# Half of the first job's products between the last groups of W's blocks, in both passes

## The edit

In each pass the first job's seven products for h = 0 are put between the groups 4 to 7: products 0 and 1 behind group 4, 2 and 3 behind group 5, 4 and 5 behind group 6, and 6 behind group 7. Its products for h = 1 follow. Groups 1 and 3 write the banks a0, b0, c0, d0 and the others a1, b1, c1, d1, so that groups 4 to 7 all use one set. Evictions, adds and the start of the running sum follow the new order. The accumulator's load of job 0 is issued ahead of its second transposes. In the second pass the four bias adds of the first job come behind all of its products' adds.

```diff
+            def bank_of(q, n):
+                return banks["abcd"[n] + ("0" if q % 8 in (1, 3) else "1")]
+            def order(job):
+                if job % B == 0:
+                    return [(i, h) for h in range(2) for i in range(NP)]
+                return [(i, h) for i in range(NP) for h in range(2)]
...
# SyncE
-                        if p and r == oi:
+                        if job == B:
+                            sp.wait_ge(s_bias, 4)
+                        elif p and r == oi:
                             sp.wait_ge(s_bias, 4 * b + 3 + r)
...
                     turn_x(0)
-                    turn_y(0)
-                    load_xh(1)
                     sp.wait_ge(s_unit, 24)
                     for at in AREAS:
                         load_acc(0, at)
+                    turn_y(0)
+                    load_xh(1)
...
# GpSimd
+                    def first_job(p):
+                        job = B * p
+                        for q in range(8 * p, 8 * p + 8):
+                            for n in range(4):
+                                t_low(q, n)
...
+                            if q % 8 in (5, 6, 7):
+                                add_run(job, 2 * (q % 8 - 5), (0,))
+                        add_run(job, 6, (0,))
+                        add_run(job, 0, (1,))
+                        first_sums(job + 1)
+                        second_sum(job + 1)
+                        add_run(job, 2, (1,))
+                        last_sum(job + 1)
+                        add_run(job, 4, (1,))
+                        add_run(job, 6, (1,))
...
+                    first_job(1)
                     pool.wait_ge(s_bias_in, 16)
                     nc.gpsimd.tensor_scalar(biasg[:, :], biasg[:, :], tg[:, 1:2], None, ALU.mult).then_inc(s_biasg, 1)
                     pool.wait_ge(s_biasg, 1)
-                    for job in range(B, JOBS):
+                    for at in ((0, 1), (1, 0), (0, 0), (1, 1)):
+                        add_bias(B, *at)
+                    for job in range(B + 1, JOBS):
...
# ScalarE
+                            if q % 8 == 4:
+                                start_run(B * p, 0)
...
# VectorE
                             for i in AT.get(q, ()):
                                 u_low(0, i)
+                            for i in {5: (1,), 6: (2, 3), 7: (4, 5)}.get(q % 8, ()):
+                                evict(B * p, i, 0)
                         for b in range(B):
                             job = B * p + b
-                            for k in range(EV):
-                                evict(job, k)
-                                if job + 1 < JOBS:
-                                    prepare(job + 1, k)
+                            for k, (i, h) in enumerate(order(job)):
+                                if b > 0 or k >= NP - 1:
+                                    evict(job, i, h)
+                                if b > 0:
+                                    if job + 1 < JOBS:
+                                        prepare(job + 1, k)
+                                elif k >= NP - 1:
+                                    prepare(job + 1, k - 4)
...
# TensorE
-                            if q >= 2:
-                                pe.wait_ge(s_wlo, 3 * (q - 1))
-                            if q in (8, 9):
-                                pe.wait_ge(s_ev, ev_of(B - 1, q - 3, 1))
+                            if q % 8 >= 2:
+                                pe.wait_ge(s_wlo, 3 * (8 * p + (0, 0, 1, 2, 3, 5, 6, 7)[q % 8]))
                             for n in range(4):
+                                if q == 8:
+                                    pe.wait_ge(s_ev, ev_of(B - 1, (4, 5, 6, 6)[n], 1))
                                 unit(q, n)
+                            for i in {4: (0, 1), 5: (2, 3), 6: (4, 5), 7: (6,)}.get(q % 8, ()):
+                                product(B * p, i, 0)
                         for b in range(B):
-                            for k in range(EV):
-                                product(B * p + b, k // 2, k % 2)
+                            for i, h in order(B * p + b):
+                                if b > 0 or h == 1:
+                                    product(B * p + b, i, h)
```

More of the change, by code:

```diff
@@ L901, in flamingo_kernel @@
                      for name in ("a0", "a1", "b0", "b1", "c0", "c1", "d0", "d1")}
-            SETS = (("a0", "a1", "b0", "b1"), ("c0", "c1", "d0", "d1"))
+            def bank_of(q, n):
[4 more added lines that the diff above has]
+                return [(i, h) for i in range(NP) for h in range(2)]
             s_unit = sem("s_unit")
@@ L936, in ev_of, with prod_of @@
             def ev_of(job, i, h):
+                if job % B == 0:
+                    return EV * job + NP * h + {1: 1, 2: 2, 3: 4, 4: 5, 5: 6, 6: 7}[i]
                 return EV * job + {1: 1 + h, 2: 3 + h, 3: 6 + 2 * h, 4: 9 + h, 5: 11 + h, 6: 13 + h}[i]
+            def prod_of(job, i, h):
+                return EV * job + order(job).index((i, h)) + 1
             def add_of(job, i, h):
+                if job % B == 0:
+                    return 8 * job + 4 * h + i // 2 + 1
                 return 8 * job + i + h + 1
@@ L1079, in last_sum, with add_run @@
                                                 ).then_inc(s_sum, 1)
-                    def add_run(job, i):
+                    def add_run(job, i, hs=(0, 1)):
                         r, oi = CHAIN[i]
-                        for h in range(2):
+                        for h in hs:
                             if i == 0:
@@ L1089, in add_run @@
                                 pool.wait_ge(s_acc_in[job % 2][2 * r + oi], 16 * (job // 2 + 1))
-                            if h == 0 and job >= B and i in (2, 6):
+                            if h == 0 and job > B and i in (2, 6):
                                 pool.wait_ge(s_bias, 4 * (job - B) + {2: 1, 6: 2}[i])
@@ L1096, in add_bias @@
                         pool.wait_ge(s_acc_in[job % 2][2 * r + oi], 16 * (job // 2 + 1))
+                        if job == B:
+                            pool.wait_ge(s_ev, ev_of(job, 6, 1))
+                            pool.wait_ge(s_add, add_of(job, 6, 1))
                         if (r, oi) == (0, 0):
@@ L1103, in add_bias @@
                                                 ALU.add).then_inc(s_bias, 1)
[L1105 to L1116, removed]
+                    def first_job(p):
[3 more added lines that the diff above has]
+                                t_low(q, n)
+                            if q == 0:
+                                rstd2_of(B - 1)
+                            if q == 1:
+                                first_sums(0)
+                            if q == 2:
+                                second_sum(0)
+                            if q == 3:
+                                last_sum(0)
+                            if q % 8 in (5, 6, 7):
[8 more added lines that the diff above has]
+                        add_run(job, 6, (1,))
+                    first_job(0)
+                    for job in range(1, B):
                         add_run(job, 0)
@@ L1123, in _ @@
                         add_run(job, 6)
-                    for q in range(8, 16):
-                        for n in range(4):
-                            t_low(q, n)
+                    first_job(1)
                     pool.wait_ge(s_bias_in, 16)
@@ L1151, in w_copy @@
                             act.wait_ge(s_tmp, 4 * (q - 2) + 2)
-                        nc.scalar.activation(tmp[:, 5 + q % 2, :], banks[SETS[q % 2][0]][:, :], ACT.Copy,
+                        nc.scalar.activation(tmp[:, 5 + q % 2, :], bank_of(q, 0)[:, :], ACT.Copy,
                                              scale=fscale[:, 0:1]).then_inc(s_sb12, 1)
@@ L1157, in b_high @@
                         act.wait_ge(s_unit, 4 * q + unit)
-                        nc.scalar.activation(wc[:, i, 0, k, CH * h:CH * (h + 1)], banks[SETS[q % 2][bank]][:, :],
+                        nc.scalar.activation(wc[:, i, 0, k, CH * h:CH * (h + 1)], bank_of(q, bank)[:, :],
                                              ACT.Copy, scale=fscale[:, 0:1]).then_inc(s_whi, 1)
@@ L1191, in start_run @@
                     def start_run(job, h):
-                        act.wait_ge(s_prod, EV * job + h + 1)
+                        act.wait_ge(s_prod, prod_of(job, 0, h))
                         if job > 0:
@@ L1206, in _ @@
                             for h in range(2):
-                                start_run(job, h)
+                                if b > 0 or h == 1:
+                                    start_run(job, h)
                             if job + 1 < JOBS:
@@ L1230, in t_make @@
                         nc.vector.scalar_tensor_tensor(
-                            out=tmp[:, s, :], in0=banks[SETS[q % 2][bank]][:, :], scalar=fscale[:, 0:1], in1=sub,
+                            out=tmp[:, s, :], in0=bank_of(q, bank)[:, :], scalar=fscale[:, 0:1], in1=sub,
```

(12 more changed lines are left out.)

## What the kernel has to compute

```python
def ffn(x, lora_A, lora_B, W, bias, lora_weights):
    h = jnp.einsum('bsd,nrd->nbsr', x, lora_A)
    lora_out = jnp.einsum('nbsr,nor->bso', h, lora_B * coef)     # coef = 2 * lora_weights
    return jnp.einsum('bsd,od->bso', x, W) + bias + lora_out
...
x = x + jnp.tanh(g_xattn[0]) * xattn(layernorm(x), ctx_1024, Wq, Wk, Wv, Wskip)
x = x + jnp.tanh(g_ffn[0]) * ffn(layernorm(x), lora_A, lora_B, W, bias, lora_weights)
```

## Where the time went without the edit

| | before |
|---|---|
| profiled execution | 2247.47 us |
| its span | 2245.7 us |
| mean granted TensorE clock | 0.988 |
| TensorE (PE) matmuls | 2182.8 us, 97% |
| VectorE (DVE) | 1525.2 us, 68% |
| ScalarE (ACT) | 903.2 us, 40% |
| GpSimd (POOL) | 971.6 us, 43% |
| PE idle between 975 and 1035 us (first pass, W's blocks) | 10.66 us of 60 |
| PE idle between 1595 and 1640 us (second pass, the first groups) | 2.36 us of 45 |

### Profiler output for the unedited kernel

How to read it: one execution, slowest core, us unless ns; L and a number is a source line. 1 busy time by engine, 2 the same in 40 slices (tenths; PEclk the granted TensorE clock), 3 DMA queues, 4 the chain that set the end, 5 groups by cost and what they waited for, 6 DMA issues and landing times.

```text
span 2245.7 us, 28467 instructions
## 1 busy us (share of the span) xinstructions
PE 2182.8 (97%) x10208; PEld 1016.9 (45%) x10208; DVE 1525.2 (68%) x2701; ACT 903.2 (40%) x1589; POOL 971.6 (43%) x714
## 2 busy tenths in 40 slices
PE   5999999999999989889999999999999999999999
PEld 2444444444444444344444444444454444444444
DVE  6888888888888878677455454545566656565653
ACT  4767777777667757544111111111251111111110
POOL 1122222222222212136445454445478777677775
PEclk7999999999999999999999999999999999999999
DMA  5677777777777795856786767686748676766763
GB/s 161 158 178 170 175 177 174 173 176 176 178 174 174 190 180 138 183 154 175 214 203 186 205 191 201 184 221 168 230 153 225 182 222 164 218 177 206 196 191 99
DMA packets 624812, 409.77 MB, mean 182 GB/s; under 512 B 524832, under 2 KB 542240, under 8 KB 624416
## 3 DMA queue, kind: packets, MB, share of 16 engines
q1 hardware_dynamic: 620064, 391.18, 67.6%
q10 hardware_dynamic: 4608, 16.78, 2.9%
HBM read 181.41 MB, written 100.66 MB: 126 GB/s over the span
## 4 chain that ended last, share of the span: by engine, by line
PE 53%; DVE 1%; ACT 1%; issue 1%; DMA 0%; POOL 0%; POOLq 0%; DVEq 0%; ACTq 0%
PE ps_b L1366 5%; PE ps_b L1364 5%; PE ps_b L1365 5%; PE ps_a L1364 5%; PE ps_c L1366 5%; PE ps_c L1364 5%; PE ps_a L1366 5%; PE ps_c L1365 5%; PE ps_a L1365 5%; PE ps_d L1364 2%; PE ps_d L1366 2%; PE ps_d L1365 2%; DVE uc L1230 1%; PE ps_a L1341 0%; DMA xr<-in_L_ffn_W 0%
## 5 line engine op out<-in xcount | busy, mean ns | idle before, releaser
L1093 POOL TENSOR_TENSOR xr<-xr,run 128x512 f32<-128x512 f32 x256 | 354.3, 1394 | 318.6 <-DVE run L1285 239.0
L361 POOL TENSOR_TENSOR ul<-u,uh 128x512 f16<-128x512 f32 x128 | 157.6, 1235 | 643.3 <-ACT uh L424 543.9
L761 PE MATMUL ps_s<-pt,vh 128*128 128x512 f16 x1024 | 308.6, 383 | 19.0 <-issue 18.8
L1189 ACT ACTIVATE un<-u32n 128x512 f16<-128x512 f32 x192 | 115.4, 625 | 503.6 <-DVE u32n L1269 215.8
L1274 DVE TENSOR_TENSOR un<-u32n,un 128x512 f16<-128x512 f32 x192 | 247.0, 1304 | 39.4 <-ACT un L1189 35.2
L443 ACT ACTIVATE pf<-ps_e,nbias,e_scale 128x512 f32<-128x512 f32 x256 | 198.6, 776 | 140.1 <-DVE nbias L587 140.0
L1299 DVE SCALAR_TENSOR_TENSOR xr<-ps_b,a_ffn,xr 128x512 f32<-128x512 f32 x64 | 48.0, 750 | 281.4 <-PE ps_b L1366 264.6
L604 DVE SCALAR_TENSOR_TENSOR pn<-pf,rinv,pn 128x512 f16<-128x512 f32 x256 | 180.9, 748 | 76.1 <-ACT pn L453 72.1
L453 ACT ACTIVATE pn<-pf,rinv 128x512 f16<-128x512 f32 x256 | 170.8, 714 | 127.4 <-DVE rinv L598 109.5
L1195 ACT ACTIVATE run<-ps_a,a_ffn 128x512 f32<-128x512 f32 x64 | 43.7, 686 | 422.8 <-PE ps_a L1366 414.9
L761 PE MATMUL ps_e<-gh,uh 128*128 128x512 f16 x512 | 195.1, 381 | 6.3 <-POOL ul L361 6.3
(11 more groups left out here) (169 smaller groups left out, 4109.9 us busy)
## 6 DMA issues: line engine op xcount, KB each, us to landing
xb<-in_x SPq DMA_DIRECT2D x64, 512.0 KB, 5.5
x_scratch<-xb SPq DMA_DIRECT2D x64, 512.0 KB, 4.4
u32n<-x_scratch SPq DMA_DIRECT2D x32, 1024.0 KB, 7.2
xr<-x_scratch SPq DMA_DIRECT2D x64, 512.0 KB, 6.6
acc_scratch<-xr SPq DMA_DIRECT2D x64, 512.0 KB, 5.8
xr<-acc_scratch SPq DMA_DIRECT2D x64, 512.0 KB, 6.7
out<-xr SPq DMA_DIRECT2D x64, 512.0 KB, 4.9
wscan<-in_L_ffn_W ACTq DMA_DIRECT2D x32, 512.0 KB, 4.1
```

The costliest lines, as they stand in the source:

```text
L361: nc.gpsimd.tensor_tensor(ul[:, ct, cols], u32[:, ct, :], uh[:, ct, cols], ALU.subtract).then_inc(s_ul, 1)
L761: ins = nc.tensor.matmul(dst, lhs, rhs, start=first and n == 0, stop=last and n == len(ops) - 1)
L1093: nc.gpsimd.tensor_tensor(o, o, run[:, h, :], ALU.add).then_inc(s_add, 1)
L1189: nc.scalar.activation(un[:, SLOT[i], 0, :], operand(i), ACT.Copy).then_inc(s_uhi, 1)
```

## Timing with the edit

The kernel now needs 1.1% more time.

The changed kernel took 2270.39 us (median of 5 runs, 2268.97 to 2273.11), the kernel before 2247.75 us beside it: a ratio of 1.0108, 95% interval 1.0089 to 1.0126. It is 1.1% slower, 22.6 us between the medians; the forecast was 2256 us.

A forecast was written before the change was run, and what follows sets the result against it. The prediction took TensorE, 97% busy, to bound the kernel: 2244 us, minus 3 for gaps, plus 11 for product 4's stall, 1 for slower clock and 3 for job 17, gives 2256 us, range 2246 to 2267.

The forecast's parts named there:

- TensorE bounds the kernel, and there is little to fill: Whole kernel: TensorE busy 97% of the span; only the stretches building W's blocks hold fillable idle time, about 3 us removable.
- small waits: First pass, building W's blocks: the 1.94 us gap before the first product and smaller waits go, about 3 us saved.
- In the first pass product 4 waits for its transposes: First pass behind group 6: TensorE stalls some 9 to 13 us, say 11, for the transpose of u 4 and 5.
- 9 us net: First pass: the terms -3 us for gaps, +11 for product 4's stall and +1 for the slower clock, taken together.
- VectorE's hold for the accumulator's load: Before group 6: VectorE's first eviction needs the load issued after group 5; with add and eviction, 8.7 to 12.4 us.
- In the second pass the bias in a row costs about 3 us: Second pass: bias scaling and four adds, 15 us, delay the store holding job 17's second transposes; about 3 us on product 4.
- The clock after a wait: First pass, after product 4's stall: TensorE's slower clock costs about 1 us.
- The price of the bias itself: Second pass, behind job 16's last add: scaling of 5.47 us and four adds of 2.35 each, 15 us in a row.

## Afterwards

### Why the prediction was right in kind and too low in size

The change made the kernel 1.1% slower, because it put waits for work that other engines had not yet done into TensorE's path, in two places: the first pass became 10.0 us longer, and the stretch from job 17 to the end 13.8 us longer. The forecast was 12 us slower, 2256 us, with a range up to 2267; 2270 was measured. It had the first place nearly right, and 3 us for the second.

1. **TensorE bounds the kernel, and there is little to fill: right.** It is 97% busy before. In the first pass the forecast let some 3 us of small waits go, and they fell from 4.4 to 1.5 us. It gave the second pass no gain. There the stretch from the first group of W to the end of the first job fell from 83.1 to 80.2 us, but 2.4 of these 2.9 us lie at one load of W, by the wait for it and the slow clock behind that wait. In the run that only put job 16's first store behind later transfers, where the order is the same up to there, the load was late again and the stretch took 82.7 us. So about 0.5 us can be put down to the new order; with one trace of the kernel before, more is not shown.

2. **In the first pass product 4 waits for its transposes: right, and the size too, in part by luck.** The forecast was a wait of 9 to 13 us, say 11, and 9 us net. The wait was 9.39 us and the whole stretch 10.0 us longer. With the u made one group earlier the wait fell to 2.27 us and the stretch from 99.2 to 90.9 us, which shows the cause. One part of the sum was idle: VectorE's hold for the accumulator's load (whose 6.7 us the forecast took from the row of the second pass's load; the first pass's has 6.6). The first eviction ran at 1034.16, before group 6 gave VectorE its first block at 1036.01. That block came 8.7 us after group 5's end, just the lower bound of the forecast's hold, but because TensorE transposed group 6 only behind products 2 and 3: here the size was luck. The wait is group 6's own tail on VectorE (to 1040.76), the low part (to 1042.91) and the transpose (4.3 us). A second wait was not in the forecast as new: product 0 waits 4.29 us for its transposes, where the group in its place had waited 2.37 us.

3. **In the second pass the bias in a row costs about 3 us: wrong in size, and the step that failed.** Job 17 to the end took 13.8 us more. The forecast saw one path: the bias (5.46 us to scale, 9.26 us for the four adds) holds job 16's first store, the store holds SyncE, and job 17's transposes come late. That path is there, and its wait was 5.51 us. The forecast missed two more paths, and how they meet.
   - The load of job 18's rows stands behind the same store. VectorE normalises these rows between job 17's evictions, in order, so the evictions behind it come late.
   - GpSimd itself is late. Job 17's first add comes behind the bias, VectorE's first eviction waits for it, and it runs 21 us after the job's start, where it was 8 us.
   - Each of these two alone makes VectorE about 12 to 13 us late, with 8.0 us of slack (before, the eviction that frees job 18's bank ended at 1724.6 and job 18 started at 1732.6), so 4 to 5 us are left as a wait before job 18's first product. In the changed kernel this wait was 3.69 us. With the store put behind job 17's transposes and job 18's load it was 4.88 us (2263.6 us in all), and with the bias adds cut to 16 of 1024 columns, which leaves most of one batch's bias out, 4.19 us (2262.1). With both there was none (2253.9), and job 17 to the end took 549.4 us, as in the kernel before.

4. **The clock after a wait: under-priced.** The forecast had 1 us for the wait of product 4, where 1.4 us was measured, and nothing for the other waits. In the second pass two products took 7.86 us after the wait of 5.51 us and 6.86 us after the one of 3.69, where 5.18 is normal; the granted clock was 0.50, the lower of its two levels, for some 5 us of work after the first. That is 2.7 and 1.7 us, and with the waits of 9.2 us it makes 13.6 of the 13.8 us. In the first pass the two products behind the wait of 4.29 us lost 2.4 us in the same way.

The price of the bias itself was right: the forecast put 15 us on it, and 14.7 were measured. GpSimd's add of 128x1024 took 2.35 us before and 2.32 in the block of four. The Trainium skill, "GPSIMD Engine Reference", section 3.1, puts two-input elementwise work at about 2.6 cycles an element at 1.2 GHz; for 1024 elements that would be an estimate of 2.2 us, and the trace agrees within 6%.

With both paths of the second pass relieved a loss of 0.40% was left, 9 us; the first pass of that run still took 10.3 us more than before. With the early u and the narrow bias adds 0.28% was left, and the wait before job 18 was still among it. All three edits in one kernel were not tried, and the narrow bias adds leave work out and are no repair, so it is open whether the interleaving could end ahead.

### What to carry to other kernels

Before work is pulled ahead on the engine that bounds the kernel, take each of its inputs and ask when it is made now, not when it is needed now. Here the last u was made 19.5 us before product 4 started in the kernel before, and in the changed kernel TensorE stood 9.4 us for its transpose. When small work is gathered into one block on an idle-looking engine (GpSimd, 43% busy), follow every queue that stands in order behind it, for here 15 us of bias held a store, and the store a transpose and a load. Where several late paths meet in one wait, taking away one of them shows little; test them together before one is called the cause, and count the slower clock that comes after a wait as part of its price.

### What the runs showed that was not expected

A wait of 3.7 to 9.4 us on TensorE cost 1.4 to 2.7 us more in the products behind it, with stretches at a granted clock of 0.50. The price does not follow the length of the wait: the longest, 9.39 us, cost the least, and with the u made earlier a wait of 2.27 us cost nothing, where one of 2.37 us in the kernel before cost 1.7 us. And a wait row can name the wrong engine: in the run with the store moved, VectorE's 17.45 us were put down to TensorE, while the add on GpSimd that it needed ended just then.
